# Six edits to a spectral mixer with a gated convolution: gates a stage later, a norm folded into weights, a product in turns

## The chip, the cores and the metric

The kernel runs on the 8 cores of one Trainium2 chip, as one program on all of them. A launch is timed as the device time of its slowest core, in microseconds; the number to predict is the median of such times.

## The reference, cut to what matters

```python
# x: (16, 32, 32, 384) float32
x = x + L0(gn(x))            # gn: group norm, 32 groups, no weights
x = x + L1(gn(x))

def L0(x):                   # per image
    h = star_scale * relu(x @ w_pw1) ** 2 + star_bias      # 384 -> 768
    f = rfft2(h)                                           # 32 x 17 frequencies, 8 blocks of 96 channels
    o1 = complex relu layer(f, w1, b1); o2 = softshrink(complex layer(o1, w2, b2), 0.01)
    return (irfft2(o2) + h) @ w_pw2                        # 768 -> 384

def L1(x):
    xc = conv1x1(x, 384 -> 16) + c1b
    scores = mean over pixels(xc) @ H_w.T + H_b            # 4 experts
    g = softmax over the best 2 of 4
    E_i = 3x3 conv on xc scaled up by 2**i, scaled down    # i = 0..3: together a 3x3 stencil
    out = sum_i g.reshape(4, 16)[i] * E_i                  # a gate of image b is used for another image
    return conv1x1(out, 16 -> 384) + c2b
```

The reshape of the gates means that an output image needs the gates of four other images. Each core makes two output images.

## The kernel before, in words

A core runs L0 for six images (NI = 6): four gate images (b = 0 to 3, of which only the group means of the result are wanted), then its two own ones (b = 4 and 5; NGATE = 4). Every engine has its own instruction list written out by hand, `iteration(b)`, and they meet at semaphores. float32 products are made as three passes of halves ("hi", "lo"): hi x hi, hi x lo, lo x hi.

One image goes through these stages on TensorE:

- `columns`: eight matmuls that begin the inverse transform of the image before; ScalarE evicts, the DMA queue of SyncE writes the result to DRAM and reads it back regrouped.
- Pixel product `pw1` (L586 to L588): 16 products of nine matmuls. ScalarE applies relu, GpSimd squares (L1502), VectorE folds pairs of rows (`fold_rows`, L1073 and L1075). From the ninth on, each `pw1` is followed by a `transform` (L597, the forward transform of a tile) and by an `inverse_rows` of the image before (L765), whose result VectorE adds to the input and takes statistics of (`bn_x1`).
- u = 0 to 8: layer 1 of the frequency pair u (L617, L627), layer 2 of pair u - 1 (L647 to L660), ScalarE and GpSimd split the hidden values in hi and lo (L950, L1517), VectorE shrinks (L1108, L1112). Twelve more `transform` calls lie among them. At u = 4 and 5 the second norm of the image before is formed: `group_mean` averages means over a group (L570), VectorE goes on (`within`, `variance`), GpSimd takes the root.
- Last product `pw2` (L681 to L683): eight output tiles of 128 x 384, each a sum over six channel tiles k. The first halves (k = 0 to 2) come ahead, the second halves (k = 3 to 5) once the mixed spectrum has been split (`mixed_hi` on ScalarE, `mixed_lo` on GpSimd, L1524). A tile at a time is finished, nine matmuls in one bank, and `pw2_out` on VectorE evicts it. The norm of the next image is formed between these: `group_mean` after the first and the third finished tile.

In image 0 GpSimd and ScalarE also split the weights of the last product (`w_pw2_upper`, `w_pw2_rest`, L1529). In image 4 the gates are formed: `pool_images` and `gate_scores` on TensorE at u = 7 and 8, then on VectorE `gate_order`, `gate_mask`, `gate_softmax`, `gate_columns` among the shrinking, and TensorE waits with `spread_gates` ahead of the second halves. In image 5 (own = 0) the first own image gets its second norm at u = 7 (`normed_x1`, L1202) and its 1x1 convolution `conv1` (L799) at u = 8; its result is copied shifted by a row up and down (`shifted` on ScalarE, `unshifted` on VectorE) into `taps`.

The end: the inverse transform of image 5 (L739, L750, L765), the stencil of the first own image (L812 to L816), norm and `conv1` of the second, and per own image six output matmuls `conv2` (L825), six additions on VectorE (`output`, L1299) and six stores. A stencil's result is evicted by ScalarE (`expert_out`, high part) and then by VectorE (`expert_lo`).

Of the kernel before, what the change touches and what calls it, by code (L numbers as in the profile page):

```python
# [6 lines left out]
F32 = mybir.dt.float32  # L7
# [6 lines left out]
P = 128  # L14
# [162 lines left out]
def build(nc, x, w_pw1, star, mlp1_in, mlp2_in, w_pw2, c1w, c1b, clw, clb, c2, gate_w, gate_b, tables, stencils, out, at):  # L177
    with ExitStack() as ctx:
# [11 lines left out]
        stencil_bank, conv2_bank = bank[4:6], bank[6:8] + bank[0:2]  # L190
# [19 lines left out]
        c1b_sb = small[0:SK, 6:7]  # L210
# [75 lines left out]
        x1n = [xn_place[:, :, :], spec_flat[:, 0:KC * TOK].rearrange("p (k n) -> p k n", k=KC)]  # L286
# [7 lines left out]
        gate_sb = sb("gate_sb", [SK, 16])  # L294
        bias_rows = nc.alloc_sbuf_tensor_at("bias_rows", [P, 2 * HT, 3, 2, H], F32, offset=hid1_at)
# [3 lines left out]
        gate_tmp = nc.alloc_sbuf_tensor_at("gate_tmp", [R, 96], F32, offset=hid0_at + (2 * MIX_TILE + 2 * HALF) * 4)  # L299
# [6 lines left out]
        gate_diag = gate_tmp[0:NGATE, 80:80 + OWN * E].rearrange("p (e j) -> p e j", e=E)  # L306
# [33 lines left out]
        chain2, var2, rstd2, x1n_ready = sem("chain2"), sem("var2"), sem("rstd2"), sem("x1n_ready")  # L340
# [114 lines left out]

        block = ctx.enter_context(nc.Block())
# [15 lines left out]
        def _(sp):  # L472
# [84 lines left out]
            for j in range(OWN):  # L557
                for n in range(2 * KC):
                    k, half = divmod(n, 2)
                    sp.wait_ge(out_ready, 2 * KC * j + n + 1)  # L560
                    sp.dma_start(out[j, :, k, by_half(half)], x_of(NGATE + j)[:, k, by_half(half)]).then_inc(out_stored, 16)
# [3 lines left out]
        def _(pe):  # L565
# [108 lines left out]
            def pw2_half(b, i, m):  # L674

                upper = 2 * i + 1 >= SPLIT[0][1] // H
                for k in range(HT * m, HT * (m + 1)):
                    pe.wait_ge(mix_sb, SPLITS * b + HT * (((1, 0), (2, 3))[m][upper]) + k % HT + 1)
                    o = pw2_bank[i][:, 0:C]
                    hi, lo = (a[:, 2 * i + 1:2 * i + 3].rearrange("p f r n -> p (f r n)") for a in (mix_hi[:, k], mix_lo[k]))  # L680
                    mm(o, hi, w_pw2_hi[:, k, :], start=(k == 0), stop=False)  # L681
                    mm(o, hi, w_pw2_lo[:, k, :], start=False, stop=False)  # L682
                    t = mm(o, lo, w_pw2_hi[:, k, :], start=False, stop=(k == 2 * HT - 1))  # L683
                if m == 1:
                    t.then_inc(pw2_ps, 1)
# [13 lines left out]
            def pw2(b):  # L699
                for j in range(2, len(FIRST_ORDER)):  # L700
                    pw2_first(b, j)
# [4 lines left out]
                if b == NGATE:  # L706
                    spread_gates()
                    pe.wait_ge(gates_read, 1)
                for j, i in enumerate(OUT_ORDER[:-1]):
                    pw2_half(b, i, 1)  # L710
                    if b < NI - 1 and j == 0:
                        group_mean(b + 1, mv[:, :, 0], mv1, gm1_ps, small_bank)
                    if b < NI - 1 and j == 2:
                        group_mean(b + 1, around, chain1, gv1_ps, small_bank)
                pe.wait_ge(pw2_sb, NP2 * b + OUT_ORDER.index(2) + 1)
# [78 lines left out]
            def conv1(j, half):  # L794

                for k in range(KC):
                    if half == 0:
                        pe.wait_ge(x1n_ready, KC * j + k + 1)
                    i = mm(c1_bank(j, half)[0:SK, :], c1w_sb[:, k, :], x1n[j][:, k, by_half(half)],  # L799
                           start=(k == 0), stop=(k == KC - 1))  # L800
                i.then_inc(c1_ps, 1)

            def stencil(j, half):

                if half == 0:
# [820 lines left out]
```

## Time and profile before

| what | value |
|---|---|
| median of 3 runs | 856.49 us (854.17 to 857.48) |
| profiled execution, its own time | 857.5 us |
| its span, slowest core (core 5) | 855.3 us; the other cores 845.5 to 855.2 |
| mean granted TensorE clock of the cores | 0.970 to 0.984 |
| busy: TensorE, VectorE, ScalarE, GpSimd | 779.6 (91%), 583.2 (68%), 308.6 (36%), 389.5 us (46%) |
| chain that ended last | TensorE 73%, VectorE 15%, GpSimd 5%, ScalarE 3% |
| of it the last product's lines L681, L682, L683 (288 matmuls each) | 6.3%, 5.7%, 5.7% |
| mean of one GpSimd split of hidden values, L1517 | 793 ns |
| one GpSimd split of a row of the last product's weights, L1529 | 1.97 us for two |

All times are of the slowest core. Lines of the chain tell what ended last; an engine's busy share is a mean over stages with different limits.

### The profile page before, as it was taken

How to read it: one execution, taken by the hardware profiler on the slowest of the kernel's cores; microseconds unless marked ns; L12 is line 12 of the kernel's file. 1: busy time of each engine (PE TensorE's matmuls, PEld its weight loads, DVE VectorE, ACT ScalarE, POOL GpSimd, SP SyncE). 2: the span in 40 equal slices, each digit the busy share in tenths (PEclk: the TensorE clock that was granted, in tenths of full speed). 3: DMA queues.
4: the chain of work that ended last, by engine and by line, in shares of the span. 5: the costliest groups of instructions: out<-in, count | busy, mean ns of one | idle time of the engine just before them, and what ended most of it. 6: DMA issues, size and time to landing. Idle time of an engine off the chain costs nothing.

```text
span 855.3 us, 13299 instructions; the slowest of 8 cores (845.5 to 855.3 us)
## 1 busy us (share of the span) xinstructions
PE 779.6 (91%) x4834; PEld 662.3 (77%) x4834; DVE 583.2 (68%) x1419; ACT 308.6 (36%) x629; POOL 389.5 (46%) x554
## 2 busy tenths in 40 slices
PE   0899989999999999999999999999996999987986
PEld 0787659998769997779897779997776997765963
DVE  5676875457887367969277877388877377873474
ACT  2345441324452325443325443334431425442112
POOL 3347556146555246563346463455461346563000
PEclk9998998999999999999999999999997999988988
DMA  8402100410300601200602102402100700300003
GB/s 239 93 12 83 34 2 20 174 54 15 97 18 21 221 8 35 84 21 12 220 14 87 35 21 78 145 14 94 28 21 1 221 14 14 105 15 10 8 1 147
DMA packets 31668, 54.15 MB, mean 63 GB/s; under 512 B 9812, under 2 KB 21268, under 8 KB 31476
## 3 DMA queue, kind: packets, MB, share of 16 engines
q1 hardware_dynamic: 31604, 53.31, 21.1%
q8 instruction: 39, 0.64, 0.3%
q14 instruction: 25, 0.20, 0.1%
HBM read 32.25 MB, written 11.01 MB: 51 GB/s over the span
## 4 chain that ended last, share of the span: by engine, by line
PE 73%; DVE 15%; POOL 5%; ACT 3%; issue 2%; DMA 1%; SPq 0%; DVEq 0%; ACTq 0%; POOLq 0%
PE bank L597 7%; PE bank L681 6%; PE bank L617 6%; PE bank L682 6%; PE bank L683 6%; PE bank L586 5%; PE bank L588 5%; PE bank L587 5%; PE bank L627 4%; PE bank L660 4%; PE bank L765 3%; PE bank L725 3%; PE bank L647 3%; DVE stat L1150 2%; POOL mix_lo L1524 2%
## 5 line engine op out<-in xcount | busy, mean ns | idle before, releaser
L1502 POOL TENSOR_TENSOR hid<-hid 128x384 f32<-128x384 f32 x96 | 86.8, 904 | 194.5 <-ACT hid L918 194.5
L1517 POOL TENSOR_TENSOR mid_lo<-mid,mid_hi 128x288 fp32r<-128x288 f32 (+1 forms) x144 | 113.5, 793 | 130.7 <-ACT mid_hi L950 128.1
L681 PE MATMUL bank<-w_pw_hi,mix_hi 128*128 128x384 f32 x288 | 104.3, 362 | 19.0 <-POOL mix_lo L1524 10.5
L586 PE MATMUL bank<-w_pw_hi,xn_hi 128*128 128x384 f32 x288 | 102.9, 357 | 9.3 <-DVE xn_lo L1197 9.3
L1524 POOL TENSOR_TENSOR mix_lo<-mix_soft,mix_hi 128x512 fp32r<-128x512 f32 x72 | 90.0, 1289 | 42.0 <-ACT mix_hi L961 42.0
L682 PE MATMUL bank<-w_pw_lo,mix_hi 128*128 128x384 f32 x288 | 100.3, 348 | 0.0
L683 PE MATMUL bank<-w_pw_hi,mix_lo 128*128 128x384 f32 x288 | 100.3, 348 | 0.0
L617 PE MATMUL bank<-spec,w 96*128 96x288 f32 (+1 forms) x384 | 100.1, 404 | 0.0
L587 PE MATMUL bank<-w_pw_lo,xn_hi 128*128 128x384 f32 x288 | 97.6, 339 | 0.0
L588 PE MATMUL bank<-w_pw_hi,xn_lo 128*128 128x384 f32 x288 | 97.5, 339 | 0.0
L597 PE MATMUL bank<-tab,hid 128*128 128x136 f32 x576 | 83.6, 289 | 15.0 <-DVE hid L1075 8.1
L597 PEld LDWEIGHTS bank<-tab,hid 128*128 128x128 f32 x576 | 75.1, 193 | 28.3 <-issue 15.9
L918 ACT ACTIVATE hid<-bank 128x384 f32<-128x384 f32 x96 | 47.0, 491 | 132.8 <-PE bank L588 132.8
L1073 DVE TENSOR_TENSOR hid<-hid 128x384 f32<-128x384 f32 x48 | 28.1, 586 | 93.4 <-POOL hid L1502 93.4
L617 PEld LDWEIGHTS bank<-spec,w 96*128 96x128 f32 x384 | 70.6, 193 | 16.0 <-issue 4.2
L681 PEld LDWEIGHTS bank<-w_pw_hi,mix_hi 128*128 128x128 f32 x288 | 56.9, 197 | 25.8 <-issue 8.7
L948 ACT ACTIVATE mid<-bank,bias1x 128x288 f32<-128x288 f32 (+1 forms) x96 | 46.8, 487 | 81.9 <-PE bank L617 81.9
L1112 DVE SCALAR_TENSOR_TENSOR mix_soft<-bank,below_at,mix_soft 96x288 f32<-96x288 f32 (+1 forms) x144 | 71.6, 497 | 5.1
L1108 DVE SCALAR_TENSOR_TENSOR mix_soft<-bank,bias,spec 96x288 f32<-96x288 f32 (+1 forms) x144 | 70.4, 489 | 3.5 <-PE bank L660 3.4
L950 ACT ACTIVATE mid_hi<-mid 128x288 fp32r<-128x288 f32 (+1 forms) x144 | 62.0, 431 | 4.6
L586 PEld LDWEIGHTS bank<-w_pw_hi,xn_hi 128*128 128x128 f32 x288 | 55.0, 191 | 11.0 <-DVE xn_lo L1197 10.3
L647 PE MATMUL bank<-mid_hi,w2x_hi 128*96 128x288 f32 (+1 forms) x192 | 59.8, 311 | 3.5 <-POOL mid_lo L1517 2.5
(185 smaller groups left out, 1579.3 us busy)
## 6 DMA issues: line engine op xcount, KB each, us to landing
xin<-in_x SPq DMA_DIRECT2D x33, 512.0 KB, 5.5
by_row<-mix SPq DMA_DIRECT2D x40, 192.0 KB, 2.7
spec<-by_row SPq DMA_DIRECT2D x40, 192.0 KB, 3.8
spec<-spec SPq DMA_DIRECT2D x36, 136.0 KB, 2.3
mix_soft<-spec SPq DMA_DIRECT2D x36, 72.0 KB, 2.0
mix_soft<-spec SPq DMA_DIRECT2D x36, 64.0 KB, 2.0
x_last<-in_x SPq DMA_DIRECT2D x3, 512.0 KB, 6.6
out<-xin SPq DMA_DIRECT2D x6, 256.0 KB, 2.3
```

What stands on the lines that cost most here:

```text
L586: mm(o, hi, w_pw1_hi[:, k, cols], start=(k == 0), stop=False)
L587: mm(o, hi, w_pw1_lo[:, k, cols], start=False, stop=False)
L588: i = mm(o, xn_lo[:, k, t], w_pw1_hi[:, k, cols], start=False, stop=(k == KC - 1))
L597: i = mm(col_bank[t // 2][:, t % 2 * 2 * NFOLD:(t % 2 + 1) * 2 * NFOLD], hid_m[m][:, 2 * t + 1 - parity, j * P:(j + 1) * P], fold_table_sb ...
L617: t = mm(o, w1_of[r][:, kb, 0:P], spec[:, slot(kb), r, lo:hi], start=(r == 0), stop=(r == 1))
L647: mm(o, w2x_hi[:, kb, cols], upper, start=True, stop=False)
L681: mm(o, hi, w_pw2_hi[:, k, :], start=(k == 0), stop=False)
L682: mm(o, hi, w_pw2_lo[:, k, :], start=False, stop=False)
L683: t = mm(o, lo, w_pw2_hi[:, k, :], start=False, stop=(k == 2 * HT - 1))
L1502: g.tensor_tensor(r, r, r, ALU.mult).then_inc(square_sb, 1)
L1517: g.tensor_tensor(mid_lo[at_], mid[at_], mid_hi[u // 4][at_], ALU.subtract).then_inc(mid_lo_sb, 1)
L1524: g.tensor_tensor(kept_of(mix_lo[tile], half), kept_of(mix_soft[tile], half), kept_of(mix_hi[:, tile], half), ALU.subtract).then_inc(mix_s ...
```

## The change

- Gates: `pooled_out`, `gate_order` and `gate_mask` run on VectorE at the start of image 5, `gate_softmax` and `gate_columns` after its second fold; `pool_images` and `gate_scores` stand around the first `pw1` of image 5, `spread_gates` and `gates_out` at u = 7.
- Own norm: the convolution runs on the raw image with weights scaled by the group's root (`scaled_conv1`), and the product of mean and weights (`mean_through`) is taken off the bias (`own_bias`). `conv1` moves behind layer 2.
- Last product: second halves go in turns over three banks, then over four (`pw2_part`), k outermost. VectorE forms the next norm's variance ahead of the first two evictions. In image 5 the first half into bank 0 comes last.
- Pixel stage: `inverse_rows` stands ahead of `transform`; the last `fold_rows` ahead of the second `bn_x1`.
- Weight splits: two a unit on ScalarE at u = 1 to 3; on GpSimd at u = 2 to 6.
- End: outputs by halves of an image, among the stencils; six output banks instead of four.

```diff
@@ tensor: pw2
-                for j in range(2, len(FIRST_ORDER)):
+                for j in (2, 3, 4, 5, 6) if b < NI - 1 else (3, 4, 5, 6, 2):
                     pw2_first(b, j)
...
-                if b == NGATE:
-                    spread_gates()
-                    pe.wait_ge(gates_read, 1)
-                for j, i in enumerate(OUT_ORDER[:-1]):
-                    pw2_half(b, i, 1)
-                    if b < NI - 1 and j == 0:
+                for k in range(HT, 2 * HT):
+                    for i in OUT_ORDER[0:3]:
+                        pw2_part(b, i, k)
+                    if b < NI - 1 and k == HT:
                         group_mean(b + 1, mv[:, :, 0], mv1, gm1_ps, small_bank)
-                    if b < NI - 1 and j == 2:
+                    if b < NI - 1 and k == HT + 1:
                         group_mean(b + 1, around, chain1, gv1_ps, small_bank)
+                for k in range(HT, 2 * HT):
+                    for i in OUT_ORDER[3:7]:
+                        pw2_part(b, i, k)
@@ tensor: conv1, new mean_through
+            def mean_through(j, to):
+                pe.wait_ge(scaled, j + 1)
+                for k in range(KC):
+                    i = mm(to[0:SK, 8:9], c1w_of[j][:, k, :], group_avg, start=(k == 0), stop=(k == KC - 1))
+                i.then_inc(mean_ps, 1)
@@ tensor: iteration
+                if b == NGATE + 1:
+                    pool_images()
                 for n in range(NT):
                     pw1(b, n)
+                    if b == NGATE + 1 and n == 0:
+                        gate_scores()
...
+                    if tail and n - NT < 2 * KC:
+                        inverse_rows(b - 1, n - NT)
                     for group in groups_beside(n):
                         transform(b, *group)
-                    if tail and n - NT < 2 * KC:
-                        inverse_rows(b - 1, n - NT)
...
+                    if own >= 0 and last:
+                        mean_through(own, small_bank)
...
-                    if own >= 0 and last:
-                        conv1(own, 0)
-                        pe.wait_ge(soft_sb, 4 * UNITS * b + 4 * (UNITS - 1))
-                        conv1(own, 1)
+                    if b == NGATE + 1 and u == 7:
+                        pe.wait_ge(var2, b)
+                        spread_gates()
...
-                    if b == NGATE and u == 7:
-                        pool_images()
-                    if b == NGATE and u == 8:
-                        gate_scores()
                     if u > 0:
                         layer2_y(b, u - 1)
+                if own >= 0:
+                    conv1(own, 0)
+                    pe.wait_ge(soft_sb, 4 * UNITS * b + 4 * (UNITS - 1))
+                    conv1(own, 1)
                 pw2(b)
@@ tensor: the end
-            stencil(0, 1)
+            mean_through(1, front_bank[1])
             conv1(1, 0)
             conv1(1, 1)
-            for n in range(2 * KC):
-                conv2(0, n)
+            stencil(0, 1)
+            for n in range(0, KC):
+                conv2(n)
             stencil(1, 0)
-            stencil(1, 1)
-            for n in range(2 * KC):
-                conv2(1, n)
+            for n in range(KC, 2 * KC):
+                conv2(n)
+            stencil(1, 1, slice(0, 2))
+            for n in range(2 * KC, 3 * KC):
+                conv2(n)
+            stencil(1, 1, slice(2, NV))
+            for n in range(3 * KC, 4 * KC):
+                conv2(n)
@@ scalar: iteration
+                    if b == NGATE + 1 and n == 2:
+                        gate_exp()
...
-                    if not tail and 1 <= u <= 2 * HT:
-                        w_pw2_upper(u - 1)
+                    for k in range(2 * (u - 1), 2 * u) if not tail and 1 <= u <= HT else ():
+                        w_pw2_upper(k)
+                act.wait_ge(l2_ps, 4 * UNITS * (b + 1))
                 if own >= 0:
                     shifted(own, 0)
+                mixed_hi(b, UNITS - 2)
+                if own >= 0:
                     shifted(own, 1)
-                if b == NGATE:
-                    gate_exp()
-                act.wait_ge(l2_ps, 4 * UNITS * (b + 1))
-                mixed_hi(b, UNITS - 2)
                 mixed_hi(b, UNITS - 1)
@@ vector: normed_x1 is replaced
+            def scaled_conv1(j):
+                dve.wait_ge(rstd2, NGATE + j + 1)
+                v.tensor_scalar(c1w_of[j][:, :, :], c1w_sb[:, :, :], group_rstd, None, ALU.mult).then_inc(scaled, 1)
+            def own_bias(j, mean):
+                dve.wait_ge(mean_ps, j + 1)
+                ge(dve, taps_sb, TAPS * j)
+                v.tensor_tensor(c1b_own, c1b_sb, mean[0:SK, 8:9], ALU.subtract).then_inc(c1b_ready, 1)
@@ vector: iteration
+                if b == NGATE + 1:
+                    pooled_out()
+                    gate_order()
+                    gate_mask()
                 for n in range(1, NT - 1, 2):
                     fold_rows(b, n)
+                    if b == NGATE + 1 and n == 3:
+                        gate_softmax()
+                        gate_columns()
...
+                            fold_rows(b, 2 * NT - 1)
                             bn_x1(b - 1, 1)
-                            fold_rows(b, 2 * NT - 1)
...
-                                for k in range(KC):
-                                    normed_x1(own, k)
+                                gates_out()
+                                scaled_conv1(own)
+                                clear_borders(own)
...
                     within(b + 1, gm1_ps, small_bank, step1, chain1)
+                if more:
+                    variance(b + 1, gv1_ps, small_bank, var1)
                 pw2_out(b, 0)
                 pw2_out(b, 1)
                 if more:
-                    variance(b + 1, gv1_ps, small_bank, var1)
                     normed(b + 1, 0)
@@ gpsimd: iteration
-                    if not tail and u >= 5:
-                        for k in range(2 * (u - 5), 2 * (u - 4)):
-                            w_pw2_rest(k)
+                    for k in {2: (0,), 3: (1,), 4: (2,), 5: (3, 4), 6: (5,)}.get(u, ()) if not tail else ():
+                        w_pw2_rest(k)
```

VectorE's list at the end follows the same order: `scaled_conv1(1)`, `own_bias(1)`, `expert_lo(0, 0)`, `unshifted(1, ...)`, `expert_lo(0, 1)`, three outputs, `expert_lo(1, 0)`, five outputs, `expert_lo(1, 1)`, four outputs.

## Rows read from the trace of the kernel before

**Rows 1.** Waits of TensorE over the span: total, times, longest us

```profile
PE bank L681 <- ACT xn_place L982: 5.0, 1, 5.0
...
PE bank L791 <- DVE gate_tmp L1256: 4.7, 1, 4.7
```

**Rows 2.** Chain that ended last, images 0, 3, 4, 5: start us, us, what

```profile
119.74 1.92 PE bank L617 x8
...
159.58 5.16 PE bank L725 x16
...
495.37 1.93 PE bank L617 x8
...
531.01 5.16 PE bank L725 x16
...
619.19 1.92 PE bank L617 x8
...
666.29 5.16 PE bank L725 x16
...
754.45 1.92 PE bank L617 x8
...
806.48 5.37 PE bank L739 x48
```

**Rows 3.** Timeline, images 4 and 5: start us, us, engine line op, count [idle before <-releaser]

```profile
641.39 1.18 DVE L1245 TENSOR_TENSOR gate_tmp<-gate_tmp 4x4 f32<-4x4 f32 x1
...
676.03 0.56 DVE L1073 TENSOR_TENSOR hid<-hid 128x384 f32<-128x384 f32 x1 [9.15 <-POOL hid L1502]
```

**Rows 4.** Timeline of image 5: normalising, GpSimd beside it, convolution

```profile
758.34 2.25 DVE L1202 TENSOR_SCALAR xn_place<-xin,gst 128x1024 f32<-128x1024 f32 x3
...
758.43 2.74 POOL L1517 TENSOR_TENSOR mid_lo<-mid,mid_hi 128x256 fp32r<-128x256 f32 x1 [0.29 <-ACT mid_hi L950]
...
770.86 5.31 PE L799 MATMUL bank<-xn_place,c1w_sb 128*96 128x512 f32 x12
```

**Rows 5.** Timeline of GpSimd in image 0

```profile
96.16 0.80 POOL L1517 TENSOR_TENSOR mid_lo<-mid,mid_hi 128x288 fp32r<-128x288 f32 x1 [1.06 <-ACT mid_hi L950]
...
124.42 1.97 POOL L1529 TENSOR_TENSOR w_pw_lo<-xn_place,w_pw_hi 128x384 fp32r<-128x384 f32 x2
```

**Rows 6.** Timeline of TensorE in image 3's pixel stage and after

```profile
427.51 1.19 PE L597 MATMUL bank<-tab,hid 128*128 128x136 f32 x8 [1.11 <-DVE hid L1075]
...
428.54 1.05 PE L765 MATMUL bank<-tab,spec 128*128 128x128 f32 x8
...
456.33 1.17 PE L597 MATMUL bank<-tab,hid 128*128 128x136 f32 x8 [0.72 <-DVE mix L1085]
```

**Rows 7.** Timeline of image 2: statistics of the next image's norm

```profile
396.20 0.16 DVE L1175 SCALAR_TENSOR_TENSOR gst<-gst,mv 128x3 f32<-128x3 f32 x1
...
397.45 0.28 PE L570 MATMUL bank<-gst,tab 128*128 128x3 f32 x2
```

**Rows 8.** Timeline of the end, own images

```profile
827.72 2.26 DVE L1202 TENSOR_SCALAR spec<-x_last,gst 128x1024 f32<-128x1024 f32 x3 [0.66 <-POOL gst L1533]
...
831.02 7.30 PE L799 MATMUL bank<-spec,c1w_sb 128*96 128x512 f32 x12
...
843.62 1.08 PE L812 MATMUL bank<-mix 96*96 96x512 f32 x2
...
848.24 2.64 PE L825 MATMUL bank<-expert_all,c_parts 96*128 96x512 f32 x6 [1.60 <-issue]
...
848.74 3.68 DVE L1299 TENSOR_TENSOR x_last<-bank,x_last 128x512 f32<-128x512 f32 x6 [0.60 <-PE bank L825]
```

**Rows 9.** Windows: busy time of each engine, granted clock, DMA share, GB/s

```profile
834.00:835.00 1.00, 1.00 (x2) 0.28 (x1) 0.00 (x0) 0.00 (x0) 0.00 (x0) 0.53 0.00 0
```

**Rows 10.** Timeline of TensorE in layer 2, image 3, two neighbouring banks

```profile
506.29 0.28 PE L649 MATMUL bank<-mid_lo,w2x_hi 128*96 128x256 f32 x1
...
506.41 0.28 PE L647 MATMUL bank<-mid_hi,w2x_hi 128*96 128x256 f32 x1
```

More of the change, by code:

```diff
@@ L454, in build @@
         TAPS = 3 * 2 + 2
+        OUTPUTS = [(j, k, half) for j in range(OWN) for half in range(2) for k in range(KC)]
         block = ctx.enter_context(nc.Block())
@@ L556, in _ @@
             sp.dma_start(c2_in, c2).then_inc(c2_loaded, 16)
[L557 to L561 removed]
+            for n, (j, k, half) in enumerate(OUTPUTS):
+                sp.wait_ge(out_ready, n + 1)
+                sp.dma_start(out[j, :, k, by_half(half)], x_of(NGATE + j)[:, k, by_half(half)]).then_inc(out_stored, 16)
             sp.wait_ge(out_stored, 16 * 2 * KC * OWN)
@@ L976, in shifted @@
                 act.wait_ge(c1_ps, 2 * j + half + 1)
+                if half == 0:
+                    act.wait_ge(c1b_ready, j + 1)
                 for s in (0, 2):
                     rows_, to, take = shift_of(s, half)
-                    fn(taps[j][rows_, to], c1_bank(j, half)[rows_, take], ACT.Identity, bias=c1b_sb[rows_, 0:1]).then_inc(taps_sb, 1)
+                    fn(taps[j][rows_, to], c1_bank(j, half)[rows_, take], ACT.Identity, bias=c1b_own[rows_, 0:1]).then_inc(taps_sb, 1)
                 s, row, here = ((0, 0, 0), (2, H - 1, H // 2 - 1))[half]
@@ L1284, in unshifted @@
                 dve.wait_ge(c1_ps, 2 * j + half + 1)
+                dve.wait_ge(c1b_ready, j + 1)
                 rows_, to, take = shift_of(1, half)
-                v.tensor_scalar(taps[j][rows_, to], c1_bank(j, half)[rows_, take], c1b_sb[rows_, 0:1], None, ALU.add).then_inc(taps_sb, 1)
+                v.tensor_scalar(taps[j][rows_, to], c1_bank(j, half)[rows_, take], c1b_own[rows_, 0:1], None, ALU.add).then_inc(taps_sb, 1)
             def expert_lo(j, half):
@@ L1370, in iteration @@
                         shrunk(b, 4 * (u - 2))
-                    if b == NGATE and u == 8:
-                        pooled_out()
+                    if own >= 0 and u == UNITS:
+                        own_bias(own, small_bank)
                     for group in group_of(u, 0):
@@ L1476, in _ @@
             variance(last, gv2_ps, front_bank[1], var2)
-            for k in range(KC):
-                normed_x1(1, k)
+            scaled_conv1(1)
+            own_bias(1, front_bank[1])
             dve.wait_ge(c2_hi_ready, 1)
@@ L1482, in _ @@
             expert_lo(0, 0)
-            expert_lo(0, 1)
             unshifted(1, 0)
             unshifted(1, 1)
-            for n in range(2 * KC):
-                output(0, n)
+            expert_lo(0, 1)
+            for n in range(KC):
+                output(n)
             expert_lo(1, 0)
+            for n in range(KC, 3 * KC - 1):
+                output(n)
             expert_lo(1, 1)
-            for n in range(2 * KC):
-                output(1, n)
+            for n in range(3 * KC - 1, 4 * KC):
+                output(n)
         @block.gpsimd
```

104 lines of the change are left out of this document (48 added, 56 removed).

## The prediction

> **What bounds the kernel now.** I read the views in this order. Cores and clock first (the table): all eight cores lie within 1.2% of one another, so the slowest stands for the launch. Then the chain that ended last: TensorE holds 73% of it, so a microsecond counts only if TensorE waits for it or runs it at the low clock. Then the chain as a ruler, because the six images run the same stages: in every image I take the first matmul of the last frequency pair (L617) and the first matmul after the product (L725, in the last image L739). From the one to the other image 3 needs 35.64, image 0 39.84, image 4 47.10 and image 5 52.03 us [rows 2]. Images 1 and 2 repeat image 3. So the tuned loop hardly waits, and three images carry 4.20, 11.46 and 16.39 us more than the loop. The waits say what the excess is: the gate softmax on VectorE in image 4, the first convolution's taps in image 5 [rows 1], and around each such wait TensorE's granted clock falls from 1.00 to 0.50, which is 1.2 instead of 2.4 GHz.
>
> **Image 4: the gates.** All gate work leaves this image's product stage, both TensorE waits and the slow clock behind them with it. Image 4 then does what image 3 does: -11.46 us [rows 2].
>
> **Image 5: where the gates go.** Added on TensorE, ahead of and behind the first pixel product, are three and two tiny matmuls; I take 0.5 us, bounds 0.3 and 0.8 (a matmul pair of this size takes 0.28 [rows 7]). On VectorE come 17 small steps. VectorE sits idle 9.15 us before its first fold there [rows 3], so the first ten are covered; seven lie between its second and third fold, while GpSimd squares. A step that read two tiles took 1.18 us instead of about 0.15 where GpSimd was busy [rows 3]. The Trainium skill, "SBUF — State Buffer", section "Who interferes with whom", says that VectorE with two SBUF inputs and GpSimd exclude each other for a whole instruction; by that rule each of those steps can wait for a whole square. The trace agrees with its 1.18. Alone the seven steps take 1.4 us, with two or three holds some 3.5. Folds come every 3.15 us (18 matmuls of 0.175) from 676.03 on and take 1.1 [rows 3], so between the second and the fourth, for which TensorE waits, 4.1 us are free: covered. Price without cover: 3 us (second rival). The spreading matmul and the copy of the gates come at u = 7, in VectorE's place of the old normalisation.
>
> **Image 5: own norm in the weights.** Three normalising instructions of 2.25 us go; one over 288 instead of 3072 elements comes (0.3 us by size), with 0.65 us of gate copies and 0.25 us of clears. In the trace GpSimd's subtraction beside the three took 2.74 us, until 761.17 [rows 4]; its fellows take about 0.8 (793 ns in the table), so the first split of the mixed spectrum starts 1.9 us sooner and TensorE's wait before the product shrinks to the loop's. The mean's three tiny matmuls fall into that wait. The convolution moves behind layer 2, so VectorE gets its last shrink pairs 5.3 us earlier; the taps, finished after the convolution, are now wanted only by the last of five first halves, some 6 us later. So the 5.0 us wait for taps [rows 1] goes. What remains is the loop's 35.64, less two group means (0.45), plus the convolution at full clock, 5.31 [rows 4]: 40.5 us in place of 52.03, -11.5. If the shifted copies on ScalarE still held the mixed splits, 3 us of it would stay.
>
> **Image 0: weight splits.** GpSimd's last two splits (1.97 us from 124.42 [rows 5]) stand directly ahead of the first mixed split. Spread over earlier units, they go into gaps before its next work, the tightest of them 1.06 us for one split of 0.97 [rows 5]. Image 0 falls to the loop's time: -4.2 [rows 2]; if the extra GpSimd work holds VectorE's folds, 1 us less.
>
> **Every image: the last product in turns.** The matmuls are the same 126 and switch banks every three instead of every nine. The second group mean now stands after two turns instead of three products: at TensorE's pace of 0.175 us a matmul (17.7% of the chain for 864) it is reached 1.55 us earlier, 395.9 instead of 397.45, while VectorE has its input ready at 396.36 [rows 7]. TensorE waits 0.45 us in each of images 0 to 4, all later turns behind it: +2.25 (bounds 0 and 3). Behind it VectorE's queue meets its fourth result 3.6 us later than now; I find its fifth result, which the next stage wants, at 407.6, and TensorE there at 407.6. Zero slack: I cost it at nothing and carry 0 to 3 us.
>
> **Every image but 0: pixel product before the transform.** TensorE waits 1.11 us before the first transform; the pixel product after it takes 0.9 and needs a DMA that in the DMA view has landed by then, so it fills this wait [rows 6]. But the last fold now precedes five statistics instead of four on VectorE (0.6 us each), and the transform that already waits 0.72 us stands behind them [rows 6]: 0.9 gained, 0.7 given back. I take -0.2 each, -1.0 for five images; bounds -4.5 and +0.5.
>
> **The end by halves.** The scale is ready at 827.72 plus 0.3; the mean (three pairs of 0.28, at the low clock about 1.1) ends at 829.2, against a convolution start at 831.02 [rows 7, 8]. But the first image's second stencil, which covered the normalising, must now follow. The old convolution took 7.30 instead of 5.31, since the granted clock was low until almost 835 (0.53 on average from 834 on [rows 9]). If it comes back at the same moment, the new one, 1.8 us earlier at half speed, ends at 837.4. Then stencil 3.0 (843.62 to 846.64), three outputs' matmuls 1.3 (2.64 for six), stencil 3.0, 1.3, two fifths of the last stencil 1.75, 1.3, the rest 1.2: 850.2. The evictions behind it take 1.60, and four outputs remain, not six: 0.5 + 4 x 0.61 [rows 8]. The last output leaves VectorE at 854.7 instead of 852.4; with a shorter queue of stores I take +1.5. Bounds -1 (clock stays up) and +3. No part issues another DMA; the last stores only change order.
>
> **Sum.** -11.46 + 0.5 - 11.5 - 4.2 + 2.25 - 1.0 + 1.5 = -23.9 us. The profiled execution itself took 857.5 (span 855.3): 833.6. The median of the runs shown is 1.0 lower, 856.5, so I predict 832.6. Its own range, from the bounds, is 828 to 837.
>
> **Rivals.**
> 1. *The small reorderings pay.* The end gains 1 instead of losing 1.5, the group mean does not wait (2.25), the filled waits keep 0.5 each: 832.6 - 2.5 - 2.25 - 1.5, about 826. For it: each wait is under 0.5 us and sits on one instruction's order. Against: the rows give those orders.
> 2. *The gate chain turns into a new wait.* If each of the seven steps is held for 1.18, they take 8.3 us, the last fold is late by some 3 us beyond the cover, and the clock drops behind it (some 6 us at half speed, as before 835 here, 3 us lost): 832.6 + 6, about 839. Against: only so many squares run there.
> 3. *VectorE's queue in the turned product.* Every microsecond by which its fifth result is late is paid in five images: 1.5 us late gives 840. For: zero slack.
> 4. *Slower: the turns cost the clock.* The Trainium skill, "TensorE: Matmul & The Clock Gate", section "A second HAM failure mode: psum-queue depth-cycling", tells of a kernel that cycled through its PSUM banks, idled briefly between groups, and swung between both clocks. As a mechanism here: the 63 matmuls of the second halves at half clock cost 63 x 0.17 = 10.7 us an image; three of six images so struck (32 us) outweigh the gain, six give about 897. Against: layer 2 already changes bank every three matmuls, with starts 0.12 us apart [rows 10], at a granted clock of 1.00.
> 5. *The change does not take its waits away:* the convolution's taps still hold TensorE and only image 4 and 0 gain: 832.6 + 8, about 841.
>
> **Chances.** Forecast (828 to 837) 0.60; first rival 0.13; second 0.09; third 0.07; fourth 0.03; fifth 0.06; something else 0.02. The range reaches from the first rival over the forecast to the second, third and fifth: 824 to 841. Less than 0.5% either way, 4.3 us, is about what a measurement of this kernel can't tell from no change. All but the fourth and part of the unnamed lie below 852: faster 0.95, within 0.01, slower 0.04.
>
> **What would show it.** Right: image 4's stretch from L617 to the columns equals image 3's; image 5's is near 41 us with no wait over 1 us and a granted clock of 1.00; image 0's is near 36; a new wait of the second group mean near 0.4 us in images 0 to 4; the wait before the first transform gone, the one behind the statistics at 1.4; the end, from the first inverse column matmul, at 50 us instead of 49. Wrong: a wait for the folds in image 5's pixel stage, a clock of 0.50 in any product stage, or columns that wait for VectorE.

## The result and the profile after

The changed kernel takes 836.12 us, the median of four runs (834.7 to 893.58; the last was a disturbed launch and is left out of the ratio), against 855.33 before on the same chip: ratio 0.9768, 95% interval 0.9735 to 0.98, so it is faster. 832.6 was forecast: the median lies 3.5 us above it and 0.9 us inside the range of 828 to 837, and by these medians 19.2 us are gained. The profiled execution took 834.7 with a span of 832.6 on its slowest core: 22.8 and 22.7 us less than before, where the sum said 23.9. These two executions flatter the change, as that of the kernel before was the slowest of its launches and that of the changed kernel the fastest; the median core's span fell from 851.9 to 831.4, by 20.5 us. TensorE is busy for 92% of the span (91% before).

The chain again as the ruler, core 2 (start us, us, what; L620 is the old L617, L732 the old L725), and in the last line the timeline's first inverse column matmul:

```profile
119.20 1.92 PE bank L620 x8
...
155.49 5.18 PE bank L732 x16
...
492.51 1.92 PE bank L620 x8
...
528.79 5.17 PE bank L732 x16
...
616.80 1.92 PE bank L620 x8
...
653.10 5.17 PE bank L732 x16
...
741.91 1.92 PE bank L620 x8
...
782.23 5.52 PE L746 MATMUL bank<-tab,spec 128*128 128x128 f32 x48
```

Beside [rows 2]: image 0's stretch from L620 to the columns fell from 39.84 to 36.29, image 3's *rose* from 35.64 to 36.28, image 4's fell from 47.10 to 36.30. The timeline before has its first inverse column matmul at 806.32, 0.16 ahead of the chain's row; counted so on both sides, image 5's stretch fell from 51.87 to 40.32, and the end, from 782.23 to 832.6, takes 50.4 instead of 49.0. The front of an image, from its predecessor's columns to L620, takes 88.0 instead of 88.2; image 5's takes 88.8, image 2's 88.4, with a new wait of 0.6 for a DMA. By images, fronts included: -4.1, +0.5, +0.9, +0.5, -11.0, -10.9, and +1.4 at the end: -22.7.

These numbers are of the slowest core. The same ruler was laid on all eight cores of every run below; the table has the median over the cores, in us (image 0 from the start to L620 and from there to the columns; image 3's front; the stretches of images 3 to 5; the end from the first inverse column matmul to the last instruction).

| kernel | 0: start, stretch | 3: front, stretch | 4 | 5 | end | ratio to before |
|---|---|---|---|---|---|---|
| before | 118.2, 39.4 | 88.18, 35.64 | 47.65 | 49.90 | 47.4 | 1 |
| changed | 119.3, 36.3 | 88.01, 36.27 | 36.33 | 40.36 | 48.1 | 0.9768 |
| changed, again | 119.6, 36.3 | 88.03, 36.28 | 36.33 | 40.34 | 48.0 | 0.9760 (0.9745 to 0.9775) |
| gates_only | 117.2, 39.4 | 88.36, 35.92 | 35.70 | 50.80 | 48.3 | 0.9866 (0.9822 to 0.9909) |
| tile_by_tile | 119.5, 35.65 | 88.16, 35.64 | 35.69 | 40.34 | 47.9 | 0.9682 (0.9647 to 0.9718) |
| mean_later | 119.8, 35.65 | 88.02, 35.64 | 35.70 | 40.34 | 48.4 | 0.9727 (0.9710 to 0.9745) |
| splits_late | 118.0, 39.8 | 88.02, 36.28 | 36.32 | 40.35 | 47.8 | 0.9748 (0.9711 to 0.9786) |
| taps_early | 119.9, 36.3 | 88.20, 36.27 | 36.32 | 44.45 | 48.7 | 0.9765 (0.9724 to 0.9807) |
| conv_first | 119.9, 36.3 | 88.02, 36.28 | 36.33 | 41.39 | 48.3 | 0.9781 (0.9765 to 0.9797) |
| fold_later | 119.4, 36.3 | 87.71, 36.27 | 36.32 | 40.35 | 47.5 | 0.9757 (0.9732 to 0.9782) |
| end_by_image | 119.3, 36.3 | 88.01, 36.26 | 36.32 | 40.35 | 50.5 | 0.9785 (0.9762 to 0.9808) |
| end_filled | 119.4, 36.3 | 88.02, 36.27 | 36.33 | 40.35 | 43.8 | 0.9704 (0.9686 to 0.9721) |
| three_places | 119.4, 35.65 | 87.72, 35.65 | 35.71 | 40.36 | 43.8 | 0.9666 (0.9652 to 0.9681) |
| four_places | 119.6, 34.4 | 87.72, 34.41 | 34.47 | 39.50 | 43.7 | 0.9552 (0.9537 to 0.9566) |

Where the clock does not fall, a stretch of images 1 to 5 of the changed kernel repeats from core to core within some 0.1 us, a ratio only within 0.2 to 0.4%: a part of 3 us is read from the table's stretches, not from a ratio. `gates_only`, `tile_by_tile`, `splits_late` and `taps_early` ran on one chip, on which the kernel before takes 861.3 us; there cores 4 to 7 spend stretches of 4 to 6 us at a granted clock of 0.81, and their fronts are longer for it (88.3 to 88.4 where cores 0 to 3 have 88.0, image 3 of `tile_by_tile`). The waits of TensorE from image 2's columns to image 3's (total us, times, longest), first before, core 5:

```profile
PE bank L681 <- POOL mix_lo L1524: 1.3, 3, 0.5
PE bank L597 <- DVE mix L1085: 1.2, 2, 0.7
PE bank L597 <- DVE hid L1075: 1.1, 1, 1.1
```

and after, core 2:

```profile
PE bank L600 <- DVE mix L1116: 1.7, 2, 1.3
PE bank L683 <- POOL mix_lo L1561: 1.3, 3, 0.5
...
PE bank L573 <- DVE gst L1206: 0.4, 1, 0.4
PE bank L600 <- DVE hid L1106: 0.2, 1, 0.2
```

The wait for the fold (`hid`) fell by 0.9, the one for the folded mix rose by 0.5, and the group mean's 0.4 is new; GpSimd's three waits for the splits stayed. Over the whole span no wait for the taps or the gates is left.

### The profile page after: what moved, and what is told of

It reads as the page before. It is cut to its first block, busy times and chain, and to the rows that moved or that the text cites. A ratio compares the mean times of both kernels' runs of the same rounds, so it can differ in the third digit from the quotient of the medians.

```text
span 832.6 us, 13331 instructions; the slowest of 8 cores (828.8 to 832.6 us)
## 1 busy us (share of the span) xinstructions
PE 769.4 (92%) x4846; PEld 652.3 (78%) x4846; DVE 594.1 (71%) x1417; ACT 308.3 (37%) x629; POOL 394.8 (47%) x554
## 4 chain that ended last, share of the span: by engine, by line
PE 65%; DVE 14%; issue 6%; POOL 6%; DMA 3%; ACT 3%; SPq 1%; POOLq 0%; DVEq 0%; ACTq 0%
PE bank L600 7%; PE bank L620 6%; PE bank L683 5%; PE bank L589 5%; PE bank L685 5%; PE bank L684 5%; PE bank L591 4%; PE bank L590 4%; PE bank L630 4%; PE bank L663 4%; POOL mix_lo L1561 4%; PE bank L732 3%; PE bank L772 3%; PE bank L650 2%; DVE stat L1181 2%
## 5 line engine op out<-in xcount | busy, mean ns | idle before, releaser
L1539 POOL TENSOR_TENSOR hid<-hid 128x384 f32<-128x384 f32 x96 | 89.0, 927 | 193.0 <-ACT hid L946 193.0
L1554 POOL TENSOR_TENSOR mid_lo<-mid,mid_hi 128x288 fp32r<-128x288 f32 (+1 forms) x144 | 111.4, 778 | 131.7 <-ACT mid_hi L978 129.1
L683 PE MATMUL bank<-w_pw_hi,mix_hi 128*128 128x384 f32 x288 | 100.3, 348 | 6.9 <-POOL mix_lo L1561 6.9
L620 PE MATMUL bank<-spec,w 96*128 96x288 f32 (+1 forms) x384 | 99.0, 401 | 0.0
L684 PE MATMUL bank<-w_pw_lo,mix_hi 128*128 128x384 f32 x288 | 96.8, 336 | 0.0
L685 PE MATMUL bank<-w_pw_hi,mix_lo 128*128 128x384 f32 x288 | 96.8, 336 | 0.0
L600 PEld LDWEIGHTS bank<-tab,hid 128*128 128x128 f32 x576 | 73.0, 192 | 26.7 <-issue 19.6
L1104 DVE TENSOR_TENSOR hid<-hid 128x384 f32<-128x384 f32 x48 | 33.1, 690 | 70.7 <-POOL hid L1539 70.2
L620 PEld LDWEIGHTS bank<-spec,w 96*128 96x128 f32 x384 | 70.0, 191 | 15.8 <-issue 4.2
L963 ACT ACTIVATE mix<-bank 128x272 f32<-128x272 f32 x72 | 28.6, 398 | 100.2 <-PE bank L600 100.1
L683 PEld LDWEIGHTS bank<-w_pw_hi,mix_hi 128*128 128x128 f32 x288 | 54.1, 188 | 12.8 <-POOL mix_lo L1561 8.1
```

The lines of the kernel that those rows point to most:

```text
L600: i = mm(col_bank[t // 2][:, t % 2 * 2 * NFOLD:(t % 2 + 1) * 2 * NFOLD], hid_m[m][:, 2 * t + 1 - parity, j * P:(j + 1) * P], fold_table_sb ...
L620: t = mm(o, w1_of[r][:, kb, 0:P], spec[:, slot(kb), r, lo:hi], start=(r == 0), stop=(r == 1))
L1539: g.tensor_tensor(r, r, r, ALU.mult).then_inc(square_sb, 1)
L1554: g.tensor_tensor(mid_lo[at_], mid[at_], mid_hi[u // 4][at_], ALU.subtract).then_inc(mid_lo_sb, 1)
```

## The experiments

Each is the changed kernel with one edit, except where it says otherwise. The numbers measured are those of the table.

**The gates by themselves** (`gates_only`: the kernel before, with the calls moved as in the diff and nothing else).

> The kernel before with one part of the change alone: the gate work moves from image 4's last product to the front of image 5; image 5 still normalises its own image, convolves ahead of the last layer 2, and nothing else moves. Theory (each part's price stands by itself): image 4's stretch falls by 11.46 to 35.64 us, image 5's front grows by 0.8 us as in the changed kernel; with the old wait for the taps (5.0) unchanged, 10.7 us are gained, about 844.7 us against 855.3. Rival 1 (gates and normalisation collide): the gates' copies stand on VectorE directly ahead of the three normalising steps, 0.9 us more, and the splits on GpSimd and the convolution start later by that: image 5's stretch 53 to 54 instead of 52.03, about 846. Rival 2 (the gates were not what held image 4): its stretch keeps over 40 us, above 848.

Image 4's stretch fell from 47.65 to 35.70, image 5's front grew by 0.8 and its stretch by 0.9. The ratio of 0.9866 is a gain of some 11 us on that chip (7.8 to 15.3 by its interval), so the launches agree with the forecast 10.7, but loosely. So the gates stand by themselves. The 0.9 is not the first rival's price: normalising does start 2.0 us later behind the first matmul of the last frequency pair (6.0 instead of 4.0), yet on cores 3 and 6, where the clock is low as briefly as on cores 1, 2 and 4 before (twice 3.4 us), the stretch is 49.8 us as there. It was low for longer on six cores, before on four, and the 0.9 goes with that; whether the later normalising brings it on is not shown. The chain of core 3, image 4's stretch:

```profile
618.84 1.92 PE bank L618 x8
...
654.52 5.16 PE bank L723 x16
```

**The turns undone** (`tile_by_tile`) and **the turns with a later mean** (`mean_later`).

```diff
-                    if b < NI - 1 and k == HT + 1:
+                    if b < NI - 1 and k == HT + 2:
                         group_mean(b + 1, around, chain1, gv1_ps, small_bank)
```

> The changed kernel with the last product's second halves again tile by tile, the first group mean after the first tile and the second after the third, VectorE's variance behind the first two outputs; all else as changed. Theory: the turns bring nothing in images 1 to 4 and cost the wait of the second group mean, 0.65 us a stretch (36.29 instead of 35.64): the five stretches of images 0 to 4 return to 35.64, 3.2 us faster than the changed kernel, about 833 us, span 829.4. Rival 1 (the turns give GpSimd's mixed splits time that another part of the change needs): TensorE's wait for the splits rises from 1.3 us an image, in image 5 too, and the time stays within 1 us of the changed kernel's or rises. Rival 2 (the turns themselves slow TensorE): the gain is over 4 us, more than the waits that go.

> The changed kernel with its turns, but the second group mean after the third turn and not after the second (one line). The tile-by-tile order gave back 0.65 us in each of the five stretches; this run says whether that was the place of the mean or the turns themselves. Theory (the place): the mean's input is ready when TensorE comes to it, its wait of 0.4 goes, and the stretches of images 0 to 4 fall from 36.29 to 35.6 to 35.8. Rival 1 (the turns cost TensorE something by themselves, more changes of bank): the stretches stay at 36.0 or more. Rival 2 (the next image's normalisation comes too late): the next front grows over 88.0 by 0.5 us or more.

Both give 35.64 to 35.70 in the stretches, within 0.06 what the kernel before has, with the next front unchanged. So the 0.65 us a stretch is the place of the second mean; the turns by themselves cost TensorE nothing and bring nothing either: the waits for the splits are 1.3 us an image in all three. The pair of the second mean, first in the changed kernel, core 2, then in `mean_later`, core 3:

```profile
517.37 0.39 PE L573 MATMUL bank<-gst,tab 128*128 128x3 f32 x2 [0.36 <-DVE gst L1206]
...
517.43 0.28 PE L573 MATMUL bank<-gst,tab 128*128 128x3 f32 x2
```

From the start of the matmul ahead of the pair to the start of the one behind it 0.94 us pass (516.67 to 517.61) instead of 0.32 (517.25 to 517.57): that is 0.62 of the 0.65. The idle that is listed, 0.36, is smaller because it counts from the end of a matmul of 0.34, while matmuls here start every 0.17. The waits of `mean_later`, core 3, from 407 to 531 us as above; none is of L573:

```profile
PE bank L600 <- DVE mix L1116: 1.7, 2, 1.3
PE bank L683 <- POOL mix_lo L1561: 1.3, 3, 0.5
PE bank L650 <- POOL mid_lo L1554: 0.4, 1, 0.4
PE bank L600 <- DVE hid L1106: 0.2, 1, 0.2
...
```

**Image 5, the order of the first halves** (`taps_early`) and **the place of the convolution** (`conv_first`).

```diff
-                for j in (2, 3, 4, 5, 6) if b < NI - 1 else (3, 4, 5, 6, 2):
+                for j in (2, 3, 4, 5, 6):
```

> The changed kernel with the first halves of image 5's product in the order of the other images: the one that needs the bank of the convolution, and so the finished taps, stands first and not last. Theory: in the changed kernel the last matmul of the convolution starts at about 760 us and the last tap is written at 762.8, so TensorE waits some 2.3 us; the granted clock stays up or falls for a few us (up to 3 more): image 5's stretch 42.6 to 45.6 instead of 40.32, time 838.4 to 841.4. Rival (the old wait of 5.0 us was the normalisation's doing alone, and the order of the halves covers nothing): the stretch stays at 40.3 to 40.8.

> The changed kernel with image 5's convolution back ahead of the last layer 2 (norm in the weights, order of the first halves as changed). Theory (the place behind layer 2 gives VectorE its last shrink pairs 5.3 us earlier): with the convolution in front again, the next first half needs a shrink pair that comes 1.0 us after layer 2, so TensorE waits 1.0 to 1.5 us, the splits of the mixed spectrum come 5 us later but are wanted later too, and image 5's stretch is 41.3 to 41.9 instead of 40.35, up to 2 us more where the clock falls. Rival 1 (the place of the convolution is worth nothing once the norm is in the weights): 40.3 to 40.6. Rival 2 (the place carries most of the 9.5 us that image 5's stretch fell): 44 us or more.

With the old order of the halves TensorE waits for the taps again, core 2:

```profile
PE bank L683 <- ACT xn_place L1012: 2.3, 1, 2.3
```

and the stretch is 42.9 on three cores and 44.5 on five. With the convolution in front, the wait is for VectorE's shrink pair, core 3:

```profile
PE bank L683 <- DVE spec L1143: 0.8, 1, 0.8
```

and the stretch 41.4. Image 5 fell by 9.5 us on the median core; the order of the halves holds 2.6 to 4.1 of it, the place behind layer 2 another 1.0. The rest, 4.4 to 5.9, would belong to the normalisation itself (2.25 of VectorE and the GpSimd step that it held [rows 4]); that is by subtraction and not shown, as it was not undone alone.

**Image 0, the splits late again** (`splits_late`).

> The changed kernel with the splits of the last product's weights again late in image 0: GpSimd's six at the fifth to seventh unit in pairs, ScalarE's one a unit. Theory: GpSimd's two splits stand ahead of the first mixed split again and image 0's stretch from the last frequency pair to the columns rises by 3.5 to 4.2 us, from 36.29 to 39.8 to 40.5; ahead of it image 0 loses the 0.54 us that it had gained: 3.5 to 4.7 us slower, about 840. Rival (the turned product now asks for the later mixed splits later and covers part of it): the stretch rises by less than 2.5 us.

The stretch rose by 3.5 us, as the theory has it, but the start of image 0 became *shorter* by 1.3, against what I wrote. The spread splits give that back ahead: waits of TensorE from 60 to 119 us on core 2, changed kernel,

```profile
PE bank L600 <- DVE mix L1116: 1.1, 1, 1.1
PE bank L630 <- ACT mid L976: 1.0, 1, 1.0
PE bank L650 <- DVE mix_soft L1143: 0.6, 2, 0.4
PE bank L650 <- DVE spec L1143: 0.4, 1, 0.4
```

and with the splits late:

```profile
PE bank L630 <- ACT mid L976: 1.0, 1, 1.0
PE bank L600 <- DVE mix L1116: 0.5, 1, 0.5
PE bank L650 <- POOL mid_lo L1554: 0.4, 1, 0.4
PE bank L650 <- DVE spec L1143: 0.2, 1, 0.2
```

0.6 more behind the folds, 0.6 + 0.4 against 0.4 + 0.2 in layer 2: 1.0 us. Against `tile_by_tile` and `taps_early`, on the same chip, the start is shorter by 1.5 to 1.9. Net the spreading is worth 1.6 to 2.2 us. Whether ScalarE's or GpSimd's splits cost it is open: both were moved.

**The last fold** (`fold_later`: `fold_rows(b, 2 * NT - 1)` behind `bn_x1(b - 1, 1)` again).

> The changed kernel with VectorE's last row fold behind the second statistic again, as before the change; the pixel product stays ahead of the transform. Theory (the 1.3 us that TensorE waits for the folded mix in images 1 to 5 is one statistic of 0.6 longer than before because the fold was moved ahead of it): that wait falls to 0.7 and the fronts of images 1 to 4 from 88.01 to about 87.4, some 3 us over five images. Rival (the fold is wanted by TensorE as early as it now stands): the wait for the folded mix falls by 0.6, a wait for the fold itself rises by as much, and the fronts stay at 88.0.

Between both: the front falls by 0.3. On core 2 the wait for the mix fell by 0.5 to 0.6 and the one for the fold rose by 0.5; not all of each was on the path:

```profile
PE bank L600 <- DVE mix L1116: 1.2, 2, 0.7
PE bank L600 <- DVE hid L1106: 0.7, 2, 0.4
```

**The end: as before** (`end_by_image`), **and with its waits filled** (`end_filled`).

```diff
             stencil(0, 0)
+            stencil(0, 1, slice(0, 1))
             group_mean(last, mv[:, :, 0], mv2, gm2_ps, front_bank[0])
+            stencil(0, 1, slice(1, 2))
             group_mean(last, around, chain2, gv2_ps, front_bank[1])
+            stencil(0, 1, slice(2, NV))
             mean_through(1, front_bank[1])
             conv1(1, 0)
             conv1(1, 1)
-            stencil(0, 1)
-            for n in range(0, KC):
+            for n in range(0, 4):
                 conv2(n)
             stencil(1, 0)
-            for n in range(KC, 2 * KC):
+            for n in range(4, 2 * KC):
                 conv2(n)
...
```

This is the edit of `end_filled` on TensorE. ScalarE and VectorE also evict the second stencil ahead of the shifted copies, and VectorE does the first image's six outputs in one go. `end_by_image` restores the order of the kernel before on all three engines, with its four output banks.

> The changed kernel with the end in the order of the kernel before (the whole second stencil under the second group mean's chain, six outputs of the first image, both stencils of the second image, six outputs), but with the norm in the weights as changed. Theory: the stencil covers the wait of 1.28 us and on most cores the clock stays up, so the convolution takes 5.4 us; it starts 1.7 us later than in the changed kernel; the end is that of the kernel before, 47.4 us on most cores, 49.0 where the clock falls, so 0.7 to 1.4 us shorter than the changed kernel's. Rival (the end by halves pays through its shorter tail of outputs and stores): the end is 49 to 51 us, longer than the changed kernel's.

> The changed kernel with another order at the end: the second stencil of the first image is cut into three pieces of 0.8 to 1.3 us, and they stand in the three waits of the statistics (0.76, 0.91, 1.28 us), ahead of the first and second group mean and of the mean through the weights; the first image's outputs then follow the convolution directly. Theory (those three waits drop the granted clock to 0.50 and the convolution of 5.4 us takes 6.9 to 8.4): with them filled the convolution takes 5.4 on all cores, starts at the same time, and the stencil of the second image starts some 4 us earlier; the end from the first inverse column to the last store falls from 48 (median core) and 50.4 (slowest) to 44 to 46. Rival 1 (the clock falls at the end whatever stands there): the convolution keeps 6.9 us or more and the end loses 1 us at most. Rival 2 (ScalarE's taps and VectorE's outputs bound the end): the convolution is at 5.4 but the end falls by less than 2 us.

The changed kernel's end on core 2, three waits one behind the other and a convolution of 8.35 us for what takes 5.37 at full clock (timeline of TensorE), and the window from 804 to 811, whose last number but two is the granted clock:

```profile
801.09 0.38 PE L573 MATMUL bank<-mv,tab 128*128 128x3 f32 x2 [0.76 <-DVE mv L1195]
802.39 0.38 PE L573 MATMUL bank<-gst,tab 128*128 128x3 f32 x2 [0.91 <-DVE gst L1206]
804.06 1.05 PE L814 MATMUL bank<-gst,c1w_sb 128*96 128x1 f32 x6 [1.28 <-DVE c1w_sb L1233]
804.97 8.35 PE L806 MATMUL bank<-x_last,c1w_sb 128*96 128x512 f32 x12
...
804.00:811.00 7.00, 6.94 (x13) 2.99 (x14) 2.02 (x5) 0.53 (x1) 0.00 (x0) 0.51 0.00 0
```

With the pieces of the stencil in the waits, core 6:

```profile
803.74 0.38 PE L573 MATMUL bank<-mv,tab 128*128 128x3 f32 x2
803.98 1.05 PE L831 MATMUL bank<-xn_place,mix 96*96 96x496 f32 x2
805.03 0.39 PE L573 MATMUL bank<-gst,tab 128*128 128x3 f32 x2
805.28 1.32 PE L831 MATMUL bank<-xn_place,mix 96*96 96x496 f32 x6
806.70 0.67 PE L814 MATMUL bank<-gst,c1w_sb 128*96 128x1 f32 x6
807.23 5.37 PE L806 MATMUL bank<-x_last,c1w_sb 128*96 128x512 f32 x12
```

No wait, and 5.37 on all eight cores, where the changed kernel has 6.85 to 8.41 and the kernel before 5.37 on six and 7.3 on two. The end falls by 4.3 us on the median core; the convolution is 1.5 to 3.0 us shorter, and the stencil that stood behind it now stands in the waits. How much the new order of the outputs adds was not taken apart. The order of before on top of the folded weights did not do what I expected: the clock fell on six cores of eight (convolution 6.8 to 7.2, end 50.1 to 50.7 us), and where it stayed up the end took 45.6 and 47.8. What the halves save in the tail can't be told apart from that.

**The mended places together**: `three_places` has the later mean, the later fold and the filled end. `four_places` also does, on GpSimd,

```diff
+                    if u == 7:
+                        mixed_lo(b, 3, slice(0, 1))
                     hidden_lo(b, u)
...
-                        mixed_lo(b, 3)
+                        mixed_lo(b, 3, slice(1, HT))
```

> The changed kernel with the three mended places together: the second group mean after the third turn, the last row fold behind the second statistic, the filled end. Theory (the three lie in different stretches and add up): 0.65 x 5 + 0.3 x 5 + 4.2 = 8.9 us less than the changed kernel on the median core, about 827 us. Rival (VectorE's later variance and fold meet somewhere, or the next wait takes a part): 829 or more.

> As the one before, and on GpSimd the first of the three splits of the mixed spectrum that now stand behind the last layer's three splits stands ahead of them, in the 2.1 us that GpSimd waits there for ScalarE. Theory (the three waits of TensorE for the splits at the start of each product, 0.46, 0.38 and 0.46 us, are one split of 1.25 us late, and now and then they drop the granted clock for 3.4 us, 1.55 us lost): the waits go, the stretches of images 1 to 4 fall by 1.3 to 34.4, none shows 1.55 more, and six images give 7 to 9 us: 818 to 821 us. Rival (the split sits on GpSimd when ScalarE's first half of the last layer comes, and layer 2 waits instead): less than 3 us.

> The changed kernel once more, unaltered, as the measure for the three runs beside it on the same chip: within 1.5 us of 836.1, its image 5 stretch 40.35 and its end 47 to 50.4 us, core by core different.

827.95, 818.6 and 835.78 us on one chip (before: 856.84). The three add up, 7.8 us of 8.9. The fourth brings another 9.4: each stretch of images 0 to 4 falls by 1.24, image 5's by 0.9, and none of its 32 in images 1 to 4 shows the 1.55 us too much that 11 of 32 show in `three_places`. GpSimd's early split ahead of the hidden ones, core 0:

```profile
484.99 1.49 POOL L1563 TENSOR_TENSOR mix_lo<-mix_soft,mix_hi 128x512 fp32r<-128x512 f32 x1
487.10 1.61 POOL L1556 TENSOR_TENSOR mid_lo<-mid,mid_hi 128x256 fp32r<-128x256 f32 x2 [0.62 <-ACT mid_hi L980]
```

## Why the prediction was right, and where it was not

The sum was met within 1.2 us on the profiled executions and missed by 3.5 us on the median of the launches, where the range held by 0.9. The two large terms carry it, and their waits went as described. Two of the small terms were mis-sized by 1 to 2 us, both to the bad, and the end met its number by another route, which is luck.

- *Image 4, -11.46.* On the profiled cores 47.10 became 36.30, of which 0.65 is the group mean: -11.45. `gates_only` shows it alone.
- *Image 5's gates, +0.5.* Measured +0.8, the upper bound. Of the seven steps between the folds two were held, as this timeline of VectorE and GpSimd in image 5 of the changed kernel shows; together the seven take 2.6 us, covered:

```profile
667.85 0.78 DVE L1280 TENSOR_TENSOR gate_tmp<-gate_tmp 4x4 f32<-4x4 f32 x1
...
669.04 0.85 DVE L1283 TENSOR_SCALAR gate_tmp<-gate_tmp 4x4 f32<-4x4 f32 x1
...
667.48 1.14 POOL L1539 TENSOR_TENSOR hid<-hid 128x384 f32<-128x384 f32 x1 [0.73 <-ACT hid L946]
669.04 0.83 POOL L1539 TENSOR_TENSOR hid<-hid 128x384 f32<-128x384 f32 x1 [0.42 <-ACT hid L946]
```

  The first ends at 668.63 and GpSimd's square at 668.62, the second at 669.89 and its square at 669.87. The Trainium skill, "SBUF — State Buffer", section "Who interferes with whom", has a VectorE instruction with two SBUF inputs contend with a GpSimd one that reads SBUF, under an exclusive lock. For the first step, which reads two tiles, the trace agrees, to 0.01 us. The second is a TENSOR_SCALAR and was held likewise.
- *Image 5's own norm, -11.5.* -11.55 on the profiled cores. The median core gained only 9.5: on the core that was slowest before, the clock had fallen for longer in this image (0.50 from 765 to 770 us, 0.74 on core 1). The sum is right as one of slowest cores, and 2 us of it were that core's chance, so luck. The order of the halves was the larger part of what hides the taps, the place of the convolution the smaller.
- *Image 0, -4.2: mis-sized.* The stretch gave 4.2 on the profiled cores, 3.8 on the median core, if the group mean's 0.65 is set aside. But the splits that were spread cost 1.3 to 1.9 us in the units they were spread over, and the step that costed those gaps as free failed. The bound that I named ("1 us less") pointed there, and I did not take it. On the profiled cores the start's own scatter (116 to 120 us before) hid it: the start fell by 0.5 there and rose by 1.2 on the median core.
- *The turns, +2.25: mis-sized.* +3.25, over the upper bound of 3: the wait came where it was forecast, but it held up TensorE's starts by 0.62, not by 0.45; of this the profile lists 0.36 as idle. That VectorE's fifth result has no slack was harmless: the columns wait for nothing.
- *Pixel product, -1.0.* -0.17 in a front, -0.8 in five, by the route described: 0.9 of the first wait gone, 0.5 given back behind the statistics (1.3 against the forecast 1.4). A wait of 0.2 for the fold stayed. But the DMA that I took as landed had not always: in image 2 the earlier pixel product waits for it, 0.6 us on the profiled core and longest on core 3 of the changed kernel, while no core waits for it in the kernel before:

```profile
PE bank L772 <- DMA spec<-by_row: 1.5, 1, 1.5
```

- *The end, +1.5.* +1.4 on the slowest cores, by luck. Up to the convolution the sum held: from the first inverse column it starts 2.0 us earlier (22.7 instead of 24.7) and, at 1.2 GHz until 811, takes 8.35 us; 8.2 was costed. What TensorE does behind it was costed at 12.8 and took 10.8 (813.16 to 823.97): three outputs were priced at 1.3, half of a row of six [rows 8] that ran at a granted clock of 0.57 and waited for its banks; at a clock of 1.00 they took 0.8. So VectorE's last output was to come 2.3 us later and came 0.3 earlier (45.75 us behind the first inverse column instead of 46.10), core 2:

```profile
825.50 2.48 DVE L1335 TENSOR_TENSOR x_last<-bank,x_last 128x512 f32<-128x512 f32 x4
```

  The 1.4 comes from the last stores instead, of which the slowest took 4.2 us to land there and 2.5 before. Core 0, whose convolution took as long (8.41), ends at 48.5. On the median core the end grew by 0.7. The prediction also took the waits ahead of the convolution, and the low clock in it, as given; `end_filled` shows that both were avoidable.
- *The fourth rival.* No clock was lost to the turns: `mean_later` has them at 35.64. Single stretches do lose 1.55 us to a fallen clock, about as often without turns (5 of 24 in images 1 to 3 before) as with them (5 of 32 in images 1 to 4 of `mean_later`). The Trainium skill, "TensorE: Matmul & The Clock Gate", section "A second HAM failure mode: psum-queue depth-cycling", puts the swing down to short idles between groups. Here the short idles do it and the bank turns alone do not: see the last section.
- *"A clock of 0.50 in any product stage"* was named as a sign of being wrong. On the slowest core no product stage shows one; on cores 1, 3 and 5 one product stage each does (0.95 over the stretch). That images 1 and 2 repeat image 3 also held for the slowest core only: on five cores of the kernel before image 2's stretch is 37.2.

## What to carry to other kernels

A wait of a few tenths of a microsecond on TensorE costs more than the idle that is listed for it (0.65 for 0.36 here), and several in a row can drop the clock, which cost up to as much again as the waits themselves (1.55 beside 1.3, 1.5 to 3.0 beside 2.95). So cut independent work into pieces of the waits' length and put one into each wait, as in `end_filled`; the pieces were there all along, whole, in the wrong place. When work is spread into an engine's gaps, price what stands behind each gap, and read small terms from a stretch that repeats on all cores, not from the launch time.

## What the runs showed of the hardware

Three waits of some 0.46, 0.38 and 0.46 us, which end within 2.4 us (changed kernel, image 3, each <-POOL `mix_lo`), leave the clock at 1.00 on core 2 and drop it on core 1, which runs the same program. Windows of core 1, the granted clock being the last but two:

```profile
498.00:500.00 2.00, 1.18 (x5) 0.89 (x6) 1.93 (x5) 0.00 (x0) 2.00 (x3) 1.00 0.04 8
500.00:502.00 2.00, 1.55 (x7) 1.23 (x6) 1.60 (x4) 0.00 (x0) 2.00 (x3) 0.76 0.08 18
502.00:504.00 2.00, 2.00 (x7) 2.00 (x7) 0.00 (x0) 0.00 (x0) 2.00 (x3) 0.50 0.39 92
504.00:506.00 2.00, 2.00 (x15) 1.91 (x14) 0.00 (x0) 0.00 (x0) 0.47 (x1) 0.88 0.00 0
```

Core 1's stretch takes 37.83 there, core 2's 36.28: 1.55 us more, and mostly that amount, on other cores and images in each run. In the eight traces with the three waits that hold no clock of 0.81 (the changed kernel twice, `mean_later`, `conv_first`, `fold_later`, `end_by_image`, `end_filled`, `three_places`), it is 38 of 256 stretches of images 1 to 4. With two of the three waits gone (`four_places`, one profiled execution) it is none of 32. At the end the same shows: with three waits ahead of the convolution the clock fell on all eight cores of the changed kernel, with the first two alone on two cores of the kernel before and on six of `end_by_image`, and with none on no core of `end_filled`. Why one core falls and the other does not stays open.
